# The carry of the gates' running sum: a row sent by DMA to the next chunk, in place of a second matrix product

**Trace summary.** One profiled execution on the slowest core, in us unless ns is written; L12 is line 12 of the kernel. 1 busy time (PEld: TensorE's weight loads), 2 busy tenths in 40 slices (PEclk: granted clock), 3 DMA queues, 4 the chain that ended last, 5 costly groups with the idle time before them and its releaser, 6 DMA issues.

```text
span 1935.3 us, 40692 instructions
## 1 busy us (share of the span) xinstructions
PE 1849.8 (96%) x14976; PEld 1405.8 (73%) x14976; DVE 1569.2 (81%) x4819; ACT 1068.5 (55%) x2572; POOL 715.2 (37%) x1073
## 2 busy tenths in 40 slices
PE   6999999999999999999999999999999999999998
PEld 4568865878758787587875878658786687866877
DVE  7977899668996789967899678996789867899675
ACT  3356655565465654656545565455654556546563
POOL 3633255322552225422254222542226422264221
PEclk8999999999999999999999999999999999999999
DMA  7010100101000010010100101001010010100101
GB/s 232 2 38 24 56 20 2 38 25 57 18 12 31 21 57 18 12 38 17 55 18 13 37 28 50 12 14 37 28 54 7 14 36 28 54 7 14 36 27 36
DMA packets 60341, 64.02 MB, mean 33 GB/s; under 512 B 17116, under 2 KB 42224, under 8 KB 60144
## 3 DMA queue, kind: packets, MB, share of 16 engines
q1 hardware_dynamic: 55536, 57.24, 8.9%
q10 hardware_dynamic: 4608, 4.20, 0.6%
HBM read 19.43 MB, written 4.19 MB: 12 GB/s over the span
## 4 chain that ended last, share of the span: by engine, by line
PE 60%; DVE 25%; issue 9%; POOL 4%; ACT 2%; DMA 0%; SPq 0%; POOLq 0%; DVEq 0%; ACTq 0%
PE psum L938 11%; PE psum L849 7%; PE psum L950 6%; PE psum L907 5%; PE psum L916 5%; PE psum L890 5%; PE psum L839 4%; DVE big L993 4%; PE psum L872 4%; PE psum L696 3%; DVE V L1005 2%; PE psum L856 2%; PE psum L823 1%; PE psum L897 1%; POOL zz L526 1%
## 5 line engine op out<-in xcount | busy, mean ns | idle before, releaser
L409 POOL TENSOR_TENSOR rstd<-ve,mhalf 128x1 f32<-128x1 f32 x192 | 106.3, 554 | 739.6 <-DVE ve L1207 482.6
L938 PE MATMUL psum<-hT,w 128*128 128x128 f32 x2560 | 325.3, 277 | 3.7 <-DVE big L1224 2.8
L938 PEld LDWEIGHTS psum<-hT,w 128*128 128x128 f32 x2560 | 304.4, 191 | 23.2 <-issue 15.6
L557 ACT ACTIVATE big<-big,gr 128x256 f32<-128x256 f32 (+1 forms) x512 | 294.3, 579 | 25.0 <-DVE gr L1171 23.8
L526 POOL TENSOR_TENSOR zz<-zz,mhalf 128x16 f32<-128x16 f32 x64 | 186.4, 2913 | 144.9 <-DVE zz L1125 144.9
L849 PE MATMUL psum<-wqkv,hT 128*128 128x512 f32 x512 | 231.5, 595 | 0.0
L557 ACT ACT_TABLE_LOAD x172 | 220.7, 1283 | 3.8 <-PEq L1254 0.8
L557 ACT ACTIVATE big<-psum 128x512 f32<-128x512 f32 (+2 forms) x192 | 135.7, 720 | 139.6 <-PE psum L849 134.3
L1165 DVE CUSTOM_DVE_ANT_0 big<-psum,band 128x256 f32<-128x256 f32 (+1 forms) x512 | 186.9, 402 | 28.2 <-issue 26.7
L557 ACT ACTIVATE hT<-psum 128x256 f32<-128x256 f32 x128 | 49.0, 383 | 240.3 <-PE psum L830 131.7
L950 PE MATMUL psum<-w,big 128*128 128x256 f32 x768 | 178.2, 382 | 3.5 <-DVE big L1224 3.1
(11 more groups left out here) (143 smaller groups left out, 3702.2 us busy)
## 6 DMA issues: line engine op xcount, KB each, us to landing
K<-K SPq DMA_DIRECT2D x64, 256.0 KB, 2.4
V<-V SPq DMA_DIRECT2D x64, 256.0 KB, 2.5
K<-x SPq DMA_DIRECT2D x32, 128.0 KB, 2.3
x<-x SPq DMA_DIRECT2D x32, 128.0 KB, 2.3
out<-V ACTq DMA_DIRECT2D x32, 128.0 KB, 1.8
w<-w SPq DMA_DIRECT2D x6, 640.0 KB
hT<-X SPq DMA_DIRECT2D x64, 56.0 KB, 1.9
wqkv<-wqkv SPq DMA_DIRECT2D x2, 1536.0 KB
```

Of the source, the lines that this page charges most:

```text
L409: g.tensor_tensor(rstd[u][:, :], ve[u][:, :], mhalf[:, 0:1], ALU.pow).then_inc(*I(u, name))
L557: return nc.scalar.activation(out_, in_, func, **kw)
L938: ins = mm(S[:, c + n * P:c + (n + 1) * P], w1_s[l][:, k, o + j * P:o + (j + 1) * P], hT[u][:, k, 1:P + 1], start=k == 0, stop=k == KD - 1)
```

**Starting point.**

| what | value |
|---|---|
| median of 3 runs | 1938.06 us (1937.13 to 1938.07) |
| the profiled execution: its time, its span | 1937.04 us, 1935.3 us |
| TensorE matmuls busy | 1849.8 us (96%) |
| VectorE busy | 1569.2 us (81%) |
| ScalarE busy | 1068.5 us (55%) |
| GpSimd busy | 715.2 us (37%) |
| DMA queue q1 | 57.24 MB, 8.9% of the 16 engines |
| chain that ended last, by engine | PE 60%, DVE 25%, issue 9%, POOL 4%, ACT 2% |

**Task.**

```python
x = L0_attn_X                                    # (4, 1024, 256)
Xn = layernorm(x)                                # 16 heads of 16
G  = clip(sigmoid(Xn.reshape(b, l, 16, 16) @ gw_w.T), 1e-6, None)
Gc = exp(clip(cumsum(log(G), axis=1), -30, 30)) + 1e-6      # running sum over all 1024 tokens
R  = silu(K @ sw_w.T)
Wc = cumsum(W * R / Gc, axis=1) * Gc             # W = K outer V
O1 = einsum('blhd,blhde->blhe', Q, Wc)
E  = V[:, 1:] - O1[:, :-1]
...                                              # W2, O2, projection, layernorm, residual
x = x + layernorm((O1 + O2) @ c_proj_w.T)
for l in range(2):                               # qkv, rotary, window-128 attention, gelu-gated FFN
    x = layer(layernorm(x) if l == 0 else x, ...)
```

**Modification.** The second product is gone. GpSimd adds acc to logG before the first product (Lsum); acc is now zero but for its row 0. VectorE copies the last 32 rows of the sum out of PSUM before the clip (Llast), and SyncE sends row 127 of that copy by DMA into row 0 of acc for the next chunk. GpSimd's former sum into acc is gone too. Each turn of the product now waits for Lsum and not for lnG, and the turns of all five engines stand in another order (the lists are cut here; GpSimd and SyncE have one turn more for each unit and chunk, the others as many as before).

```diff
--- before.py
+++ after.py
@@ -55,14 +55,14 @@
              *layered(["hT", "v", "sq", "qT", "kT", "e0", "e1", "e2", "e3", "p0", "p2", "rdT", "h2T", "gelu", "gelu2"])]
 DVE_STEPS = ["ln0_stats", "ln0_agg", "ln0_eps", "X", "Qm", "bd1", "K2T_1", "K2T",
              "rdot", "rsum", "gsum", "e1", "sig", "G", "R", "A1a", "A1b",
-             "Lmin", "Lclip", "Gc", "rGc", "u", "O1", "dS1", "En",
+             "Llast", "Lmin", "Lclip", "Gc", "rGc", "u", "O1", "dS1", "En",
              "A2a", "A2b", "O", "dS2", "lnc_stats", "lnc_agg", "lnc_eps", "lnc", "mid_x",
              "lnz_stats", "lnz_agg", "lnz_eps", "z",
              *layered(["ss", "ss_clip", "t1", "t2", "rot", "kn", "sc8", "m0", "nb0", "m1", "nb1", "m2", "nb2",
                        "m3", "nb3", "p1", "p3", "rden", "oT", "x", "st_a", "st_b", "ln_agg", "ln_eps", "hn",
                        "hid", "hid2", "x2"]),
              "lnf_stats", "lnf_agg", "lnf_eps", "lnf", "out"]
-POOL_STEPS = ["XT_halo", "ln0_rstd", "gdot", "XT_keep", "O1_halo", "gcb", "Vu", "acc", "bd2", "O1_keep", "E1", "S1", "E2", "S2",
+POOL_STEPS = ["XT_halo", "ln0_rstd", "gdot", "XT_keep", "O1_halo", "Lsum", "gcb", "Vu", "bd2", "O1_keep", "E1", "S1", "E2", "S2",
               "lnc_rstd", "lnz_rstd",
               *layered(["halo", "keep", "rnorm", "rdb", "ln_rstd", "xb2"]), "lnf_rstd"]
 
@@ -76,24 +76,24 @@
 THREADS = {"A": 0, "B": 1, "C": 2, "D": 3}
 PERIOD = {
-    "sp": "BBDDDCDAAAACCCBBBBDDDDADAAACACCBCBDBBCACA",
...
+    "sp": "DCADDBDDCAAACACCCBBBBDDDDAADACACCBADCBBBCAABB",
...
-    "pe": "DBAADBCACABCADBBDCADBDCADCADBCABBADBCCACCDCABCACADCDDABAADCBCDCDBBDABBDDBACBDCABCDBADACCDAAB"
...
+    "pe": "ADABABDCBCABCDBADCADCABDDABAADCDACDACDCBCCACBACBDCDCDBAAABCDCDCBBDABBABDCDBDDCBADBDCAADBAABB"
...
 BEGIN = {
-    "sp": {"A": (3, 1), "B": (0, 1), "C": (2, 1), "D": (2, 1)},
-    "pool": {"A": (3, 1), "B": (23, 0), "C": (24, 0), "D": (4, 1)},
-    "act": {"A": (1, 1), "B": (35, 0), "C": (38, 0), "D": (7, 1)},
-    "pe": {"A": (1, 1), "B": (47, 0), "C": (0, 1), "D": (5, 1)},
-    "dve": {"A": (2, 1), "B": (58, 0), "C": (60, 0), "D": (8, 1)},
+    "sp": {"A": (3, 1), "B": (2, 1), "C": (1, 1), "D": (2, 1)},
+    "pool": {"A": (3, 1), "B": (24, 0), "C": (25, 0), "D": (4, 1)},
+    "act": {"A": (3, 1), "B": (35, 0), "C": (38, 0), "D": (5, 1)},
+    "pe": {"A": (1, 1), "B": (48, 0), "C": (0, 1), "D": (4, 1)},
+    "dve": {"A": (2, 1), "B": (58, 0), "C": (61, 0), "D": (7, 1)},
 }
@@ -157,7 +157,7 @@
         S1, S2 = per_unit("S1", LT, P), per_unit("S2", LT, P)
         XT_halo, O1_halo = per_unit("XT_halo", KD, 1), per_unit("O1_halo", LT, 1)
         x_halo = per_unit("x_halo", DEPTH)
-        acc = per_unit("acc", LH)
+        acc, last = per_unit("acc", LH), per_unit("last", LH)
         zz, sig, gr = per_unit("zz", 2 * LH), per_unit("sig", 2 * LH), per_unit("gr", 2 * LH)
         logG, gc, uu = (per_unit(n, LH) for n in ("logG", "gc", "uu"))
         st6, mv, ve, rstd, carry = (per_unit(n, *w) for n, w in (
@@ -213,6 +213,7 @@
                                       for n in ("x_in", "x1_in", "xs_in", "stored"))
         kv_kept, row_kept = ([[sem(f"{n}{l}_{u}") for u in range(UNITS)] for l in range(DEPTH)]
                              for n in ("kv_kept", "row_kept"))
+        sum_kept = [sem(f"sum_kept{u}") for u in range(UNITS)]
         tab_in, tab_made = sem("tab_in"), [sem(f"tab_made{l}") for l in range(DEPTH)]
         w_first, w_rest, made, made2 = (sem(n) for n in ("w_first", "w_rest", "made", "made2"))
         gates_in, zeroed = sem("gates_in"), sem("zeroed")
@@ -346,6 +347,11 @@
                         if prog.first[u]:
                             load_layers()
                         yield
+                elif s == "cum":
+
+                    sp.wait_ge(dve_done[u], at(dve_done, u, "Llast"))
+                    sp.dma_start(acc[u][0:1, :], last[u][P - 1:P, :]).then_inc(sum_kept[u], 16)
+                    yield
                 elif s == "av":
 
                     sp.wait_ge(pe_done[u], at(pe_done, u, f"av_{l}"))
@@ -370,6 +376,7 @@
             walk(sp, "sp", prog, stage)
             for u in range(UNITS):
                 sp.wait_ge(stored[u], STEPS * 16)
+                sp.wait_ge(sum_kept[u], STEPS * 16)
                 for l in range(DEPTH):
                     sp.wait_ge(kv_kept[l][u], STEPS * KV_DMAS)
                     sp.wait_ge(row_kept[l][u], STEPS * 16)
@@ -459,6 +466,13 @@
                         pool.wait_ge(pool_done[u], at(pool_done, u, "XT_keep"))
                     column(O1T[u][:, :, 0:1], O1_halo[u][:, :, :], LT).then_inc(*I(u, "O1_halo"))
                     yield
+                elif s == "tok":
+
+                    pool.wait_ge(act_done[u], at(act_done, u, "lnG"))
+                    if again(u):
+                        pool.wait_ge(sum_kept[u], prog.chunk[u] * 16)
+                    g.tensor_tensor(logG[u][:, :], logG[u][:, :], acc[u][:, :], ALU.add).then_inc(*I(u, "Lsum"))
+                    yield
                 elif s == "cum":
                     pool.wait_ge(dve_done[u], at(dve_done, u, "Gc"))
                     g.tensor_tensor(gcb[u][:, :].rearrange("p (h d) -> p h d", h=LH),
@@ -470,8 +484,6 @@
                     g.tensor_tensor(values[u], pairs_of(XA[u][:, :]),
                                     uu[u][:, :].rearrange("p (j r) -> p j r", r=2)[:, :, :, None].to_broadcast(
                                         [P, LH // 2, 2, LD]), ALU.mult).then_inc(*I(u, "Vu"))
-
-                    g.tensor_tensor(acc[u][:, :], acc[u][:, :], logG[u][:, :], ALU.add).then_inc(*I(u, "acc"))
                     yield
                 elif s == "o1":
 
@@ -773,12 +785,9 @@
                     yield
                 elif s == "cum":
 
-                    pe.wait_ge(act_done[u], at(act_done, u, "lnG"))
+                    pe.wait_ge(pool_done[u], at(pool_done, u, "Lsum"))
                     pe.wait_ge(dve_done[u], at(dve_done, u, "A1b"))
-                    if again(u):
-                        pe.wait_ge(pool_done[u], before(pool_done, u, "acc"))
-                    mm(S[:, 0:LH], tri[:, :], logG[u][:, :], start=True, stop=False)
-                    mm(S[:, 0:LH], ones[:, :], acc[u][:, :], start=False, stop=True).then_inc(*I(u, "cum"))
+                    mm(S[:, 0:LH], tri[:, :], logG[u][:, :], start=True, stop=True).then_inc(*I(u, "cum"))
                     yield
                 elif s == "gcT":
 
@@ -1055,6 +1064,9 @@
                     yield
                 elif s == "cum":
                     dve.wait_ge(pe_done[u], at(pe_done, u, "cum"))
+                    if again(u):
+                        dve.wait_ge(sum_kept[u], prog.chunk[u] * 16)
+                    v.tensor_copy(last[u][P - QUAD:P, :], S[P - QUAD:P, 0:LH]).then_inc(*I(u, "Llast"))
                     v.tensor_scalar(lc[u][:, :], S[:, 0:LH], 30.0, None, ALU.min).then_inc(*I(u, "Lmin"))
                     dve.wait_ge(dve_done[u], at(dve_done, u, "Lmin"))
                     v.tensor_scalar(lc[u][:, :], lc[u][:, :], -30.0, None, ALU.max).then_inc(*I(u, "Lclip"))
```

More of the change, by code:

```diff
@@ L78 @@
 PERIOD = {
-    "sp": "BBDDDCDAAAACCCBBBBDDDDADAAACACCBCBDBBCACA",
[L80 to L83, removed]
-    "pe": "DBAADBCACABCADBBDCADBDCADCADBCABBADBCCACCDCABCACADCDDABAADCBCDCDBBDABBDDBACBDCABCDBADACCDAAB"
[L85 to L89, removed]
+    "sp": "DCADDBDDCAAACACCCBBBBDDDDAADACACCBADCBBBCAABB",
+    "pool": "ACADCCCDBADCBBBADDCAAADCCDDBCDAADCDCBACCABAADBCCABCCBDBBBBBBDBABDDCDAACCACBDAABADCBBCBDBADCA"
+          "DDBDCAADDCAABA",
+    "act": "BDADBCACCBCADACCBADADBCCBABCCBCBBDDDABAACDCBCBADDBDDDCCDADAAAABBCACCBCDACDBDCBDBBBABDDBCCABD"
+          "CADDAADDCADCBCADBCBDAAABCACBCBDACCDABADBBBCBBCBADABADCDDCCDAADAA",
+    "pe": "ADABABDCBCABCDBADCADCABDDABAADCDACDACDCBCCACBACBDCDCDBAAABCDCDCBBDABBABDCDBDDCBADBDCAADBAABB"
+          "CCDAACCDADDBCDCBDBDCDABBDCBBACCBACDACABDADABCACABDDCDDCBADBADCBBCABDBCBBAADCCDCAADBDDBAABCAD"
+          "CBBCBABCAABBDAACBADCCCDCDBAC",
+    "dve": "CADCCCDACABAADCBAADCBDBABBABADBDCCCAADCCDACDCABCDDBDADCCDCBAACADCBBABCCABACCCDDDBDCDBAAADBDA"
+          "ACCBBCBDCDCBADBDDACBBCABABDBABDAACDCDCBABCBBCBADDCBBDABBCACBCDBDBDDDCAABCDDABCBDDBDAAAADADCC"
+          "CCCBAABCDCABADDCCDABBBBBADACBBACDACBBADBACDBBDCDDDCACBABAAAAABACBDDCDDCD",
 }
 BEGIN = {
[5 rows of a table removed]
[5 rows of a table added]
 }
```

**Forecast.** The prediction took TensorE to bound the kernel where the change acts: 1938.06 us, minus 7 for the removed product, plus 1.5 for the longer chain and copies, 0 for the order, about 1932.5 us. Predicted 1932 us, range 1920 to 1945 us.

**Effect.** Change in run time: +1.7%.

The changed kernel takes 1971.16 us (median of 4 runs, 1968.21 to 1972.10) against 1937.60 us before (median of 4 runs): 1.0171 times as long, 95% interval 1.0156 to 1.0186. It is 33.6 us slower. The profiled execution took 1971.85 us, with a span of 1970.1 us.

The account below looks back on a forecast made before the run.

Parts of the forecast that it names:

- the new order counted as 0: Turns of all engines reordered: could gain or lose several microseconds of TensorE's idle time, sign unknown, entered as 0.
- the rival that the prediction named itself: Longer chain makes TensorE's sum turn or VectorE's clip wait 0.5 us in 32 turns (16 us): 1947 us; slower: 0.19.
- TensorE's queue gives back what is taken out of it: At the running sum, removing 32 second products at 0.22 to 0.34 us each saves 7 us, at most 11.
- The copies on VectorE: 32 copies of the sum from PSUM before the clip, about 168 ns each, 5.4 us in all, mostly hidden.
- The longer chain through GpSimd: From the gates' logarithm to the exponential: about 0.5 us and a handover longer per unit and chunk, mostly hidden, 1 to 2 us.
- The small DMA: Carrying the sum's row to the next chunk: has nearly a period to land; no time charged.

**Why the prediction was wrong.**

It forecast 1932 us, in a range of 1920 to 1945 us; the changed kernel takes 1971.16 us. The main cause of the outcome is the new order of the turns in the engines' fixed lists. With the order changed alone, and the old carry kept, the kernel takes 1971.28 us; with the carry changed alone, in the old order, 1944.53 us.

**The step that failed most: the new order counted as 0.** The prediction named the order as the open term, held a gain or a loss of several microseconds possible, and put none of it into the sum. It measured 33 us. The range ended 13 us above the forecast, at 1945 us, below even the 1947 us of the rival that the prediction named itself. It looked only at the 7.2 us of a period of 240 us in which TensorE was idle. The runs and the trace show three things:

- A chunk (all four units once) takes 243.2 us in place of 239.8 us even at full clock, 20.6 us over the six chunks in the middle of the kernel. In the first 80 us after unit D's sum VectorE is busy for 95 to 96% of the time in both kernels, and TensorE for 74.4 us before and 71.4 us after; in the rest of the chunk TensorE is 99% busy. From this we read that the new order fits less of TensorE's work beside VectorE; no run shows it by itself. With the order alone changed TensorE was idle for 2.2 us more per chunk and busy for 1.1 us more with the same number of records, and why it was busy longer is open.
- One piece of it is plain in the trace: GpSimd's list puts a power (a step of the norms, 2.91 us) for one unit ahead of the spread of the queries over the heads for another (3.09 us), and TensorE waits up to 3.3 us for that spread, 21.7 us in all. With the two turns exchanged the kernel takes 1955.9 us.
- The granted clock. Before, every chunk from the second on runs at 1.00. After, windows of 20 us show 0.91, and windows of 1 us within them 0.50, the lower level (1.2 GHz). There are six such dips between 240 and 1940 us. Five begin within 1.5 us of the end of the wait for the spread; with the two turns exchanged one dip is left in all. A chunk with such a dip takes 1.6 us more (244.8 against 243.2 us), one with two 4 us more (247.3 us). In the six chunks in the middle this adds up to about 9 us over six times 243.2 us. Together with the 20.6 us above that is 29.4 us of the 34.8 us by which the profiled spans differ; the rest lies before and behind these chunks.

The Trainium skill, page "TensorE: Matmul & The Clock Gate", section "HAM oscillation — how this bites in real kernels", describes a kernel that waits in every pass of its loop and falls back to half clock after each wait. The trace agrees in part: five of six dips begin within 1.5 us of the end of the wait for the spread, of 2.6 us, but two of the middle chunks have that wait and no dip. Nor does it take this wait: with it and the one behind it gone, the trace has six dips too, close behind shorter waits of 0.8 to 1.7 us. What decides between a dip and none is not shown by any run.

That the spread is not the whole of it is shown too. Exchanging the turns shortened a chunk at full clock only from 243.23 to 242.65 us, some 4 us over seven chunks, since a wait of 1.5 us for ScalarE's copy of a key tile (K2tok) stood behind it. With that copy also moved up, TensorE waited 1.7 us for VectorE's row maxima in its place, the chunk stayed at 242.61 us, and the kernel took 1961.5 us, more than with one move. Its trace has six dips of the clock against one. What makes up the 2.8 us per chunk that remain over the old order (242.6 against 239.8 us) was not singled out. That most of it lies in VectorE's turns of that stretch is read from the windows; no run moved these turns one by one.

**The step that TensorE's queue gives back what is taken out of it: wrong.** The prediction held that TensorE bounds the kernel where the change acts, since in a window of 240 us it was busy for 232.81 us and VectorE for 196.96 us. The running sum lies in the part of the chunk where VectorE is busy for about 19 of each 20 us. With the second product left out and nothing else changed the kernel took 1937.05 us, ratio 0.9992 (0.9983 to 1.0002), where the term of the sum was 7 us. The price was too high as well: TensorE was busy for 0.15 us less per product, not 0.22 us. In the six middle chunks it was busy for 3.7 us less, and they were 0.9 us shorter. Part of the rest went into TensorE's wait for VectorE at the shift, 23.1 in place of 19.7 us over the kernel; all its waits together grew by 2.5 us. The Trainium skill, page "Perfetto Trace Analysis", in section "Identifying Performance Opportunities", says that the busy share of matmuls is not a good measure of how close TensorE is to its limit, and that the most contended engine can change over the kernel. The case agrees with both: TensorE was busy for 96% of the span, and taking 64 of its records away gained nothing clear of the noise; and the busiest engine is VectorE in the first 80 us of a chunk and TensorE in the rest.

**The copies on VectorE, thought to be hidden behind the other units: wrong.** The prediction priced the 32 copies of the sum out of PSUM nearly rightly (5.4 us; 5.8 us measured) and then let them vanish in "some 40 us of a period free". That free time lies elsewhere in the chunk. In the old order the new carry took 1944.53 us with the copies and 1936.13 us without: about 8 us for 32 copies of 0.18 us. They cost more than their own length, about 0.25 us each, and a chunk became shorter by 1.07 us as VectorE's busy time in it fell by 1.11 us.

**The longer chain through GpSimd: mis-sized.** The sum had 1 to 2 us for it, and the rival had up to 16 us and 1947 us. With the copies out, and GpSimd's add and the DMA still in, the kernel took 1936.13 us against 1937.82 us before, the same ratio (0.9992) as with the second product left out alone, so the chain costs nothing that can be measured. The interval of these runs is wider than 1 to 2 us, but a chunk took 239.60 us with the chain and 239.59 us without it, which leaves well under 1 us over seven chunks. The small DMA that carries the row never held anything up, as forecast: the waits of TensorE, VectorE and GpSimd do not list it.

In the new order the carry cost nothing net (1971.16 us with it, 1971.28 us without); it only moved waits. TensorE's wait for GpSimd's spread of the gates (gcb) grew from 2.8 to 8.3 us, and the one at the sum fell from 9.1 to 5.4 us. The loss of 6 us in the old order doesn't add to the 33 us of the new one.

**What to carry to other kernels.**

Read the stage, not the mean: cut one period into windows and see which engine is busy throughout, before you price what is taken out of or put on an engine. In a kernel with fixed lists of turns, a new order is a change of its own and the biggest unknown in the sum; test it with the arithmetic left as it was, and give it a range that holds a long turn standing in front of a short-awaited one and a fall of the clock. A wait that is taken away can show the next one right behind it, as it did twice here, so count its gain by the length of the period and not by the wait.

**What was not expected of the hardware.**

- The clock's dips were worth more than the wait. Where a wait of 2.6 us ended, the granted clock fell to 0.50 for a short stretch in five of the seven chunks after the first, and a chunk with one dip took 1.6 us more. With GpSimd's turns exchanged the kernel gained 15.3 us, of which only some 4 us are shorter chunks at full clock.
- Moving one wait to another place made the kernel slower: the second move left a chunk at full clock at 242.6 us and cost 5.6 us in total, with six dips of the clock in place of one.
- A copy of 32x16 elements from PSUM took 180 ns on VectorE, about as long as the clip's first step on 128x16 (174 ns), and cost about 0.25 us of the kernel's time.
